# A fused two-layer transformer: layer 0's causal mask by GpSimd's select, expert weights by three DMAs, ScalarE's table first, new orders

## The chip, the cores and the metric

The kernel runs on the 8 cores of one Trainium2 chip, each core with two of the 16 batch elements and no exchange between cores. The metric is the device time of the slowest core, in microseconds (us), as the median of several runs. The five engines of a core are TensorE (PE, matmuls, with its weight loads shown as PEld), VectorE (DVE), ScalarE (ACT), GpSimd (POOL) and SyncE (SP, which here only issues DMAs).

## The reference

Two layers act on x of shape (16, 256, 256): for each layer, xn = layernorm(x) and x = x + attention(xn) + ffn(xn). Both attentions have 16 heads of 16 columns, a causal mask and a softmax; layer 1's turns q and k by rotary tables.

Layer 0's ffn takes its weights from a table of 16 numbers by index:

```python
w = lut[idx]                                  # gate, up: (688, 256); down: (256, 688)
h = silu(xn @ gate.T) * (xn @ up.T);  y = h @ down.T
```

Layer 1's ffn is a mixture of 8 experts of 176 hidden columns, of which each row uses the two likeliest, beside a shared expert of 352:

```python
probs = softmax(xf @ gate_w.T); topk_p, topk_i = top_k(probs, 2)
comb = (one_hot(topk_i, 8) * topk_p[..., None]).sum(1)
h = silu(xf @ w1[e].T) * (xf @ w2[e].T)       # every expert e
y = sum_e comb[:, e] * (h_e @ w3[e].T)        # plus the shared expert
```

## The kernel before

Every f32 product is done as three products of fp32r halves (high by high, high by low, low by high; lines 565 to 567). So each weight piece and each activation is split: ACT copies the high half (HI, WHI, ROTHI), and DVE or POOL subtracts it for the low one (LO, WLO, ROTLO, H).

The work is cut into named steps kind:r:j. r is 0 and 1 for layer 0 of the core's two batch elements and 2 and 3 for layer 1. ORDERS holds one hand-readable list of steps for each engine and for SP's queue, and every engine goes through its own list in order, with semaphores between them. So a step that waits holds up all that stands behind it in its list.

- Beginning: SP loads x, the uint16 indices (four chunks, CHUNKS), the table (lut), the identity and layer 0's qkv weights. DIFF subtracts neighbouring table entries. BIT (line 871) takes one bit of each index, VALUE (ACT, line 776) makes the eight pair candidates out of bit 0, and seven SELECTs (DVE, line 879, a predicated copy) for a chunk choose among them by the other three bits. WHI and WLO split the result. G:0:4 and what follows need chunk 3.
- LNS and LNN are the layernorm, X the transposes of xn, QK and V the projections. QK's result is split (line 891) and the four stacks STK of rows for the score products go through DMAs, 24 for an element.
- Attention: MAX makes the scores once, MXM adds the mask by a product of the identity and a mask tile, and DVE reduces the maxima (lines 983, 984). NM turns them into rows. ST makes the scores again, transposed and less the maximum; in layer 0 STM adds the mask in the same way (line 664), in layer 1 it isn't added, and POOL's affine_select sets the masked exponentials to zero instead (line 1079). ACT's exponential reads them into one of four prob buffers (line 828). PV is the product with the values, TR and OT the way back, PROJ the output projection.
- ffn: G is one tile of 128 hidden columns, with ACT's tanh (line 846) and DVE's two gate products (1015, 1022); H is its split, D the down product, YP, YF and YA the sums. G may be two tiles ahead of DVE.
- Expert weights: LT finds the two likeliest experts, CT transposes the weights (with a low half for the owner product), KEEP writes eight rows to DRAM, SPREAD reads them back onto 128 partitions. Hidden columns 128 to 175 of all experts make up tiles of their own, which have several owners; CB (line 616) makes their weights by a product with an owner matrix (ESEL loads it) and ACT copies them (line 817). POOL's G step multiplies the hidden tile by its weights (line 1089).
- PSUM: all units of UNIT_KINDS take the two bank pairs pair a and pair b in turn, in PE's order, so a unit waits until the one two before it has been read. WARM is eight bf16 products of zeros that keep PE busy.

## Time and profile before

| | |
|---|---|
| median of 3 runs | 221.26 us (221.09 to 221.67) |
| profiled execution | 221.16 us, span on its slowest core 219.2 us |
| spans of the 8 cores | 216.0 to 219.2 us |
| busy: PE, PEld, DVE, ACT, POOL | 191.8, 164.8, 159.5, 131.1, 95.2 us |
| mean granted clock of PE | 0.977 |
| DMA | 19.05 MB in 10,276 packets |

The span runs from the first to the last instruction of the profiled core; the rest of the execution's time lies around it. Busy times are unions of instruction spans. Matmuls are pipelined, with modelled ends, so that a row's duration is longer than the time for which it holds PE; the chain of waits shows the latter. A wait is named by the line that ended it.

### The profile page before, as it was taken

How to read it: one execution, taken by the hardware profiler on the slowest of the kernel's cores; microseconds unless marked ns; L12 is line 12 of the kernel's file. 1: busy time of each engine (PE TensorE's matmuls, PEld its weight loads, DVE VectorE, ACT ScalarE, POOL GpSimd, SP SyncE). 2: the span in 40 equal slices, each digit the busy share in tenths (PEclk: the TensorE clock that was granted, in tenths of full speed). 3: DMA queues.
4: the chain of work that ended last, by engine and by line, in shares of the span. 5: the costliest groups of instructions: out<-in, count | busy, mean ns of one | idle time of the engine just before them, and what ended most of it. 6: DMA issues, size and time to landing. Idle time of an engine off the chain costs nothing.

```text
span 219.2 us, 4589 instructions; the slowest of 8 cores (216.0 to 219.2 us)
## 1 busy us (share of the span) xinstructions
PE 191.8 (87%) x1706; PEld 164.8 (75%) x1706; DVE 159.5 (73%) x314; ACT 131.1 (60%) x224; POOL 95.2 (43%) x97
## 2 busy tenths in 40 slices
PE   0376399998999999989998999899999999999993
PEld 0366387685588977779997778778869988889993
DVE  2389998999999998367599654986387674544663
ACT  0699981988998857856637512537623635654040
POOL 5104014310441337363964995674981144343220
PEclk9999757999999999999999999999999999999999
DMA  4860456602653001999503576002653005000001
GB/s 107 245 217 0 67 95 104 171 4 38 106 88 62 4 0 13 252 263 320 168 21 54 91 240 142 7 3 43 103 95 56 3 2 194 2 0 3 28 20 48
DMA packets 10276, 19.05 MB, mean 87 GB/s; under 512 B 2560, under 2 KB 3984, under 8 KB 10000
## 3 DMA queue, kind: packets, MB, share of 16 engines
q1 hardware_dynamic: 10176, 18.68, 35.9%
q8 instruction: 13, 0.21, 0.4%
q0 software_dynamic: 80, 0.10, 0.2%
q14 instruction: 7, 0.06, 0.1%
HBM read 11.87 MB, written 0.54 MB: 57 GB/s over the span
## 4 chain that ended last, share of the span: by engine, by line
PE 51%; DVE 18%; issue 4%; ACT 2%; SPq 2%; DMA 1%; POOL 1%; DVEq 0%
PE gu L565 5%; PE gu L566 5%; PE gu L567 5%; PE acc L565 4%; DVE values L879 4%; PE pv L681 4%; PE acc L567 3%; PE acc L566 3%; DVE mx L984 3%; PE pairb L655 3%; PE paira L655 2%; PE paira L627 2%; SPq L502 2%; DVE mx L983 2%; PE pv L684 1%
## 5 line engine op out<-in xcount | busy, mean ns | idle before, releaser
L879 DVE COPY_PREDICATED values<-bits,values 128x1024 f32<-128x1024 uint16 (+1 forms) x28 | 38.0, 1387 | 1.5 <-ACT values L776 1.0
L565 PE MATMUL gu<-xT,wG 128*128 128x256 f32 x112 | 32.6, 291 | 0.1
L566 PE MATMUL gu<-xT,wG 128*128 128x256 f32 x112 | 31.6, 282 | 0.0
L567 PE MATMUL gu<-xT,wG 128*128 128x256 f32 x112 | 31.5, 281 | 0.0
L1059 POOL TENSOR_TENSOR hs<-hb,hs 128x256 fp32r<-128x256 f32 (+1 forms) x18 | 16.2, 903 | 30.4 <-ACT hs L855 30.3
L855 ACT CAST hs<-hb 128x256 fp32r<-128x256 f32 (+1 forms) x40 | 16.1, 406 | 19.5 <-POOL hb L1089 9.5
L1089 POOL TENSOR_TENSOR hb<-hb,combB 128x256 f32<-128x256 f32 x22 | 16.5, 754 | 23.2 <-DVE hb L1022 22.3
L1027 DVE TENSOR_TENSOR hs<-hb,hs 128x256 fp32r<-128x256 f32 x22 | 11.5, 528 | 18.2 <-ACT hs L855 18.2
L1015 DVE SCALAR_TENSOR_TENSOR th<-th,gu 128x256 f32<-128x256 f32 (+1 forms) x40 | 16.5, 413 | 10.4 <-ACT th L846 10.2
L776 ACT ACTIVATE values<-bits,lut,lutd 128x1024 f32<-128x1024 uint16 x16 | 18.7, 1231 | 7.1 <-DVE bits L871 5.4
L565 PEld LDWEIGHTS gu<-xT,wG 128*128 128x128 f32 x112 | 21.1, 188 | 1.2 <-DVE hb L1022 0.6
L846 ACT ACTIVATE th<-gu 128x256 f32<-128x256 f32 (+1 forms) x40 | 15.2, 382 | 11.4 <-PE gu L567 11.3
L566 PEld LDWEIGHTS gu<-xT,wG 128*128 128x128 f32 x112 | 21.1, 188 | 0.0
L567 PEld LDWEIGHTS gu<-xT,wG 128*128 128x128 f32 x112 | 21.1, 188 | 0.0
L776 ACT ACTIVATE values<-bit0b,lut,lutd 128x1024 f32<-128x1024 uint16 (+1 forms) x16 | 20.6, 1332 | 0.0
L1053 POOL TENSOR_TENSOR wG<-rawG,wG 128x1024 fp32r<-128x1024 f32 x7 | 16.7, 2385 | 4.0 <-ACT wG L766 4.0
L1046 POOL TENSOR_TENSOR wA<-values,wA 128x1024 fp32r<-128x1024 f32 (+1 forms) x3 | 7.4, 2451 | 25.2 <-ACT wA L781 25.0
L828 ACT ACTIVATE prob<-pairb 128x768 f32<-128x768 f32 x17 | 13.8, 811 | 7.0 <-PE pairb L655 3.6
L1022 DVE SCALAR_TENSOR_TENSOR hb<-th,gu 128x256 f32<-128x256 f32 (+1 forms) x40 | 16.8, 421 | 1.4
L565 PE MATMUL acc<-wA,hs 128*128 128x256 f32 x56 | 16.8, 301 | 1.0 <-POOL hs L1059 0.4
L711 PE MATMUL paira<-ident,xn 128*128 128x128 f32 x12 | 2.8, 380 | 14.9 <-DVE xn L937 14.9
L567 PE MATMUL acc<-wA,hs 128*128 128x256 f32 x56 | 15.7, 280 | 0.0
(192 smaller groups left out, 579.3 us busy)
## 6 DMA issues: line engine op xcount, KB each, us to landing
stk<-split SPq DMA_DIRECT2D x96, 64.0 KB, 2.4
rawG<-w_lin SPq DMA_DIRECT2D x7, 512.0 KB, 11.4
rawA<-w_lin SPq DMA_DIRECT2D x8, 256.0 KB, 5.1
combB<-comb_kept SPq DMA_DIRECT2D x2, 1024.0 KB, 6.6
rawQ<-w_lin SPq DMA_DIRECT2D x1, 776.0 KB, 4.5
idx<-idx SPq DMA_DIRECT2D x3, 256.0 KB, 7.0
rawB<-w_lin SPq DMA_DIRECT2D x1, 768.0 KB, 8.7
xt<-x_in SPq DMA_DIRECT2D x2, 256.0 KB, 5.0
```

The lines of the kernel that those rows point to most:

```text
L565: pe.matmul(out, lhs(0), rhs(0), start=start, stop=False, **more)
L566: pe.matmul(out, lhs(0), rhs(1), start=False, stop=False, **more)
L567: return pe.matmul(out, lhs(1), rhs(0), start=False, stop=stop, **more)
L776: act.activation(value_of(r, j), bit_of(r, 0), ACT.Identity, scale=lutd[:, j:j + 1], bias=lut[:, 2 * j:2 * j + 1]).then_inc(value_done, 1)
L846: act.activation(th[rows, g % 2, :], gu[g % 2][rows, 0, :], ACT.Tanh, scale=0.5).then_inc(tanh_done, 1)
L855: act.copy(hs[rows, g % 3, 0, :], hb[rows, g % 2, :]).then_inc(h_hi, 1)
L879: dve.copy_predicated(value_of(r, kept), bit_of(r, bit), value_of(r, other)).then_inc(select_done, 1)
L1015: dve.scalar_tensor_tensor(th[rows, g % 2, :], th[rows, g % 2, :], 1.0, gu[g % 2][rows, 0, :], ALU.add, ALU.mult)\
L1022: dve.scalar_tensor_tensor(hb[rows, g % 2, :], th[rows, g % 2, :], 0.5, up_of(g, r, j), ALU.mult, ALU.mult).then_inc(hid_done, 1)
L1053: pool.tensor_tensor(piece(r, 1), raw_piece(r), piece(r, 0).bitcast(F32), ALU.subtract)\
L1059: pool.tensor_tensor(hs[rows, g % 3, 1, :], hb[rows, g % 2, :], hs[rows, g % 3, 0, :].bitcast(F32), ALU.subtract).then_inc(h_lo["pool"], 1)
L1089: pool.tensor_tensor(hb[:, g % 2, :], hb[:, g % 2, :], combB[:, j - TS, :], ALU.mult).then_inc(weighted, 1)
```

## The change

- Layer 0 no longer adds the mask to the transposed scores (STM and the second mask tile are gone); POOL's affine_select masks its exponentials too, and PV waits for it.
- The columns 128 to 175 of the experts are laid out so that each of the three shared tiles holds 16 columns of every expert. One tile of weights then serves all three, and it comes by a DMA; CB, ESEL and the low half of comb are gone. The other weights come by two DMAs of four experts each, with a semaphore for each of the three.
- ACT runs one Exp before its first step, so that its table is loaded there.
- The loads of the beginning are steps of SP's order (XL, IDX, LUT, IDENT, MASKS, ROPE), and qkv0 is loaded and split as two pieces, qk0 and v0.
- All orders are new. WARM waits for the PV products before it to be read.

```diff
 N_GPIECE, N_DPIECE = NF[1] // 2, NF[1] // 2
-PIECES = [("qkv0", "act", "dve"), ("wo0", "act", "dve"), ("qkv1", "act", "dve"),
...
     "sp": """
-        LOAD:qkv0 LOAD:wo0 STK:0:0 STK:0:1 STK:0:2 STK:0:3 LOAD:qkv1 NM:0:0 NM:0:1 STK:1:0 STK:1:1 STK:1:2 STK:1:3
...
-        LOAD:wo1 LOAD:gu1_3 LOAD:dn1_5 LOAD:dn1_2 LOAD:dn1_3 LOAD:dn1_6 STK:2:0 KEEP:2 STK:2:1 SPREAD:2 STK:2:2
-        STK:2:3 LOAD:dn1_4 NM:2:0 NM:2:1 STK:3:0 STK:3:1 STK:3:2 STK:3:3 NM:3:0 KEEP:3 SPREAD:3 NM:3:1 OUT:2 OUT:3
+        IDX:0 LUT XL:0 XL:1 LOAD:qk0 MASKS IDENT IDX:1 LOAD:v0 IDX:2 IDX:3 LOAD:qkv1 STK:0:0 STK:0:1 STK:0:2 STK:0:3
+        NM:0:0 NM:0:1 STK:1:0 STK:1:1 LOAD:wo0 STK:1:2 NM:1:0 STK:1:3 NM:1:1 LOAD:dn1_3 LOAD:gu1_0 LOAD:gu1_1
+        LOAD:dn1_0 LOAD:dn1_1 LOAD:gu1_2 ROPE LOAD:dn1_4 LOAD:dn1_6 LOAD:gu1_5 LOAD:gu1_6 LOAD:gu1_4 LOAD:gu1_3
+        LOAD:dn1_5 LOAD:dn1_2 STK:2:0 KEEP:2 STK:2:1 SPREAD:2:0 STK:2:2 STK:2:3 SPREAD:2:1 NM:2:0 STK:3:0 NM:2:1
+        SPREAD:2:2 STK:3:1 STK:3:2 STK:3:3 NM:3:0 LOAD:wo1 KEEP:3 SPREAD:3:0 SPREAD:3:1 SPREAD:3:2 NM:3:1 OUT:2
...
     "pe": """
-        X:0 WARM:11 WARM:7 WARM:4 QK:0 WARM:0 X:1 WARM:3 V:0 MAX:0:0 MAX:0:1 MXM:0:0 WARM:13 WARM:5 MXM:0:1 MAX:0:2
-        MXM:0:2 MAX:0:3 WARM:10 MXM:0:3 WARM:6 MAX:0:4 G:0:0 MXM:0:4 MAX:0:5 MXM:0:5 WARM:2 MAX:0:6 MXM:0:6 MAX:0:7
-        MXM:0:7 NM:0:0 QK:1 NM:0:1 G:0:1 ST:0:0 ST:0:1 STM:0:0 STM:0:1 ST:0:2 STM:0:2 ST:0:3 STM:0:3 PV:0:0 ST:0:4
...
-        PV:1:0 OT:0 D:1:0 D:1:1 ST:1:2 ST:1:3 STM:1:2 STM:1:3 G:0:4 ST:1:4 ST:1:5 STM:1:4 G:0:5 STM:1:5 PV:1:1
...
+        X:0 QK:0 V:0 X:1 WARM:5 WARM:13 MAX:0:0 MXM:0:0 MAX:0:1 MXM:0:1 WARM:7 MAX:0:2 MXM:0:2 MAX:0:3 MXM:0:3 G:0:0
+        NM:0:0 MAX:0:4 MXM:0:4 WARM:8 MAX:0:5 MXM:0:5 WARM:3 MAX:0:6 MXM:0:6 MAX:0:7 MXM:0:7 QK:1 NM:0:1 WARM:4
+        ST:0:0 ST:0:1 D:0:0 ST:0:2 ST:0:3 ST:0:4 ST:0:5 PV:0:0 G:0:1 MAX:1:0 MXM:1:0 ST:0:6 PV:0:1 MAX:1:1 MXM:1:1
+        PV:0:2 MAX:1:2 MXM:1:2 MAX:1:3 MXM:1:3 G:0:2 NM:1:0 G:0:3 ST:0:7 MAX:1:4 MXM:1:4 G:1:0 D:0:1 MAX:1:5 ST:1:0
+        MXM:1:5 PV:0:3 G:1:1 D:0:2 ST:1:1 MAX:1:6 MXM:1:6 G:1:2 V:1 D:0:3 MAX:1:7 MXM:1:7 TR:0 PV:1:0 NM:1:1 G:1:3
+        ST:1:2 ST:1:3 D:1:0 G:0:4 ST:1:4 ST:1:5 D:1:1 D:1:2 G:0:5 OT:0 D:1:3 PV:1:1 ST:1:6 ST:1:7 PV:1:2 PROJ:0
+        D:0:4 PV:1:3 D:0:5 WARM:6 TR:1 G:1:4 OT:1 G:1:5 X:2 PROJ:1 QK:2 WARM:2 D:1:4 G:2:0 D:1:5 G:2:1 WARM:10
...
     "dve": """
...
-        BIT:1:3 SELECT:1:3 SELECT:1:4 MAX:0:0 MAX:0:1 MAX:0:2 BIT:2:0 SELECT:1:5 MAX:0:3 SELECT:1:6 MAX:0:4 MAX:0:5
-        MAX:0:6 MAX:0:7 BIT:2:1 BIT:2:2 SELECT:2:0 SELECT:2:1 BIT:2:3 BIT:3:0 QK:1 SELECT:2:2 SELECT:2:3 SELECT:2:4
-        SELECT:2:5 SELECT:2:6 BIT:3:1 BIT:3:2 G:0:0 MAX:1:0 G:0:1 MAX:1:1 BIT:3:3 SELECT:3:0 MAX:1:2 MAX:1:3 G:0:2
-        G:0:3 MAX:1:4 MAX:1:5 SELECT:3:1 G:1:0 SELECT:3:2 MAX:1:6 SELECT:3:3 MAX:1:7 SELECT:3:4 G:1:1 SELECT:3:5
...
+        LNN:1 SELECT:0:3 SELECT:0:4 SELECT:0:5 QK:0 SELECT:0:6 BIT:1:1 LO:v0 BIT:1:2 BIT:1:3 BIT:2:0 SELECT:1:0
+        SELECT:1:1 SELECT:1:2 SELECT:1:3 X:1 MAX:0:0 MAX:0:1 SELECT:1:4 MAX:0:2 MAX:0:3 SELECT:1:5 SELECT:1:6
+        MAX:0:4 BIT:2:1 MAX:0:5 MAX:0:6 SELECT:2:0 SELECT:2:1 MAX:0:7 G:0:0 QK:1 SELECT:2:2 BIT:2:2 BIT:2:3
+        SELECT:2:3 BIT:3:0 SELECT:2:4 SELECT:2:5 SELECT:2:6 BIT:3:1 MAX:1:0 BIT:3:2 BIT:3:3 G:0:1 MAX:1:1 MAX:1:2
+        MAX:1:3 SELECT:3:0 G:0:2 SELECT:3:1 G:0:3 MAX:1:4 SELECT:3:2 G:1:0 MAX:1:5 SELECT:3:3 SELECT:3:4 MAX:1:6
+        SELECT:3:5 SELECT:3:6 MAX:1:7 G:1:1 YP:0 TR:0 G:1:2 G:1:3 G:0:4 LO:wo0 OT:0 G:0:5 YP:1 YA:0 LO:qkv1 YF:0
...
     "pool": """
-        LNS:0 LNS:1 WLO:0 WLO:1 WLO:2 H:0:0 H:0:1 H:0:2 H:0:3 H:1:0 H:1:1 WLO:3 H:1:2 H:1:3 LO:gu1_0 H:0:4 H:0:5
-        LO:dn1_0 LNS:2 LO:gu1_1 H:1:4 LO:gu1_2 H:1:5 ESEL ROT:2 H:2:0 LNS:3 H:2:1 H:2:2 LO:dn1_1 LO:gu1_3 LO:dn1_2
...
-        G:3:9 G:3:10 G:3:11 G:3:12 G:3:13
+        LNS:0 LNS:1 WLO:0 WLO:1 H:0:0 ST:0:0 ST:0:1 ST:0:2 ST:0:3 ST:0:4 ST:0:5 WLO:2 H:0:1 H:0:2 ST:0:6 ST:0:7
+        ST:1:0 H:0:3 ST:1:1 H:1:0 WLO:3 H:1:1 ST:1:2 H:1:2 H:1:3 ST:1:3 ST:1:4 ST:1:5 H:0:4 LO:gu1_0 ST:1:6 ST:1:7
+        H:0:5 LO:dn1_3 LNS:2 LO:gu1_1 H:1:4 LO:dn1_1 LO:dn1_0 H:1:5 ROT:2 H:2:0 LNS:3 H:2:1 LO:gu1_2 LO:gu1_3 H:2:2
...
                     sp.dma_start(raw_piece(r), dram[:, col:col + width]).then_inc(piece_loaded[r], 16)
-                    if r == "wo0":
-                        load_rest()
+                elif kind == "XL":
+                    sp.dma_start(xt[:, r, :, :], dram_batch(x_in, r)).then_inc(x_loaded[r], 16)
+                elif kind == "IDX":
+                    sp.dma_start(idx_of(r), idx0[:, 0, IDX_AT[r]:IDX_AT[r] + WIDTH[r]]).then_inc(idx_loaded[r], 16)
+                elif kind == "LUT":
+                    sp.dma_start(lut[:, :], lut_in.partition_broadcast(P)).then_inc(table_loaded, 16)
+                elif kind == "IDENT":
+                    sp.dma_start(ident[:, :], ident_in).then_inc(ident_loaded, 16)
+                elif kind == "MASKS":
+                    sp.dma_start(identb[:, :].bitcast(U16), masks_in[:, 0:P]).then_inc(masks_loaded, 16)
+                    sp.dma_start(maskb[:, :].bitcast(U16), masks_in[:, P:2 * P]).then_inc(masks_loaded, 16)
+                elif kind == "ROPE":
+                    sp.dma_start(rope[:, :, :], rope_in).then_inc(const_loaded, 16)
+                    sp.dma_start(iota[:, :], iota_in).then_inc(const_loaded, 16)
...
                 elif kind == "KEEP":
-                    sp.wait_ge(comb_rows_done, r - B + 1)
-                    sp.dma_start(comb_kept[r - B], comb_rows).then_inc(comb_in_dram, 16)
+                    unit_read(sp, ("CT", r, None))
+                    sp.dma_start(comb_kept[r - B], comb_rows[:, :]).then_inc(comb_in_dram, 16)
                 elif kind == "SPREAD":
 
-                    sp.wait_ge(comb_in_dram, 16 * (r - B + 1))
-                    sp.wait_ge(qk_lo, 1)
+                    if j == 0:
+                        sp.wait_ge(comb_in_dram, 16 * (r - B + 1))
+                        sp.wait_ge(qk_lo, 1)
+                    done = TS + NE // 2 * (j + 1) if j < 2 else NF[1]
                     if r > B:
-                        sp.wait_ge(weighted, TE * (r - B))
-                    sp.dma_start(combB[:, 0:NE, :], comb_kept[r - B].partition_broadcast(P)).then_inc(comb_spread, 16)
+                        sp.wait_ge(weighted, TE * (r - B - 1) + done - TS)
+                    if j < 2:
+                        part = slice(NE // 2 * j, NE // 2 * (j + 1))
+                        sp.dma_start(combB[:, part, :], comb_kept[r - B, part].partition_broadcast(P))\
+                            .then_inc(comb_spread[j], 16)
+                    else:
+                        sp.dma_start(combB[:, NE, :], comb_kept[r - B].unsqueeze(1).broadcast_to([NE, EPART, S]))\
+                            .then_inc(comb_spread[j], 16)
...
                     pe.wait_ge(comb_cleared, 1)
+                    wait(pe, pv_out, PV_BEFORE[s])
...
-                elif kind == "CB":
-
-                    banks_free(pe, s)
-                    if r == B:
-                        pe.wait_ge(esel_loaded, 16)
-                    unit_read(pe, ("CT", r, None))
-                    for x, t in enumerate(range(NE, TE)):
-                        mm = pe.matmul(banks(s)[:, x // 2, (x % 2) * S:(x % 2 + 1) * S], esel(t),
-                                       combT[0:40, :], start=True, stop=True)
                     mm.then_inc(unit_ready, 1)
...
-                elif kind == "STM":
-
-                    for r2 in range(2):
-                        diag = banks(("ST", r, j))[:, r2, P:3 * P].rearrange("p (a c) -> p a c", c=P)
-                        mm = pe.matmul(diag, identb[:, :], maskb[:, 1:2, :].broadcast_to([P, 2, P]), start=False,
-                                       stop=True, skip_group_check=True)
+                                           start=kb == 1, stop=True, skip_group_check=True)
                     mm.then_inc(unit_ready, 1)
...
-                    if r < B:
-                        unit_read(pe, ("ST", r, 2 * j))
-                        unit_read(pe, ("ST", r, 2 * j + 1))
-                    else:
-                        pe.wait_ge(masked, NPAIR * (r - B) + 2 * j + 2)
+                    pe.wait_ge(masked, NPAIR * r + 2 * j + 2)
...
+
+            act.wait_ge(neg_half_set, 1)
...
-                elif kind == "CB":
-                    unit_filled(act, s)
-                    wait(act, weighted, TE * (r - B))
-                    act.wait_ge(qk_lo, 1)
-                    act.copy(combB[:, NE:TE, :].rearrange("p a b -> p (a b)"),
-                             flat2(banks(s)[:, :, :])[:, 0:(TE - NE) * S]).then_inc(read_out(s), 1)
+                    act.copy(comb_rows[:, :], banks(s)[0:NE, 0, 0:S]).then_inc(read_out(s), 1)
...
                     for blk in range(BLK):
-                        for at in (0, 32):
-                            dve.scalar_tensor_tensor(comb[:, blk, at:at + NE], ex[:, blk, :], rsum[:, blk:blk + 1],
...
-                    dve.tensor_tensor(combT[32:40, :], banks(s)[32:40, 0, 0:S], combT[32:40, :].bitcast(F32),
-                                      ALU.subtract).then_inc(read_out(s), 1)
+                        dve.scalar_tensor_tensor(comb[:, blk, 0:NE], ex[:, blk, :], rsum[:, blk:blk + 1], sel1[:, blk, :],
+                                                 ALU.mult, ALU.mult).then_inc(comb_done, 1)
...
                     pool.wait_ge(hid_done, g + 1)
-                    if j == TS:
-                        pool.wait_ge(comb_spread, 16 * (r - B + 1))
-                    elif j == TS + NE:
-                        unit_read(pool, ("CB", r, None))
-                    pool.tensor_tensor(hb[:, g % 2, :], hb[:, g % 2, :], combB[:, j - TS, :], ALU.mult).then_inc(weighted, 1)
+                    if (j - TS) % (NE // 2) == 0:
+                        pool.wait_ge(comb_spread[(j - TS) // (NE // 2)], 16 * (r - B + 1))
+                    pool.tensor_tensor(hb[:, g % 2, :], hb[:, g % 2, :], combB[:, min(j - TS, NE), :], ALU.mult).then_inc(weighted, 1)
```

## Rows read from the trace of the kernel before

**Rows 1.** Busy time by stretch: stretch, length, each engine's busy us, granted clock, DMA.
```profile
0.00:20.00 20.00, 9.39 (x60) 8.84 (x60) 11.67 (x23) 12.61 (x12) 6.04 (x12) 1.00 0.52 156
20.00:40.00 20.00, 14.00 (x97) 11.80 (x96) 18.83 (x27) 14.59 (x16) 3.83 (x2) 0.74 0.51 83
...
50.00:82.00 32.00, 30.81 (x312) 24.46 (x312) 30.88 (x46) 26.98 (x40) 8.94 (x7) 1.00 0.31 51
...
82.00:107.20 25.20, 23.68 (x227) 20.67 (x227) 15.24 (x30) 18.11 (x35) 15.47 (x14) 1.00 0.74 212
...
125.00:216.00 91.00, 88.13 (x813) 77.19 (x811) 56.85 (x133) 39.96 (x92) 46.46 (x53) 1.00 0.25 58
```

**Rows 2.** The chain that ended last: start, us, what.
```profile
78.06 1.64 DVE values L879
```

**Rows 3.** Who PE waited for, 107.2 to 216 us: us, times, longest.
```profile
PE acc L565 <- POOL hs L1059: 0.4, 1, 0.4
PE pairb L606 <- DVE comb L973: 0.4, 1, 0.4
PE acc L565 <- POOL wA L1053: 0.4, 1, 0.4
```

**Rows 4.** Time line of DVE: start, us, what, [idle before and its releaser].
```profile
4.82 0.40 DVE L871 TENSOR_SCALAR bits<-idx 128x1024 uint16<-128x1024 uint16 x1
...
8.03 0.17 DVE L864 TENSOR_TENSOR lutd<-lut 128x8 f32<-128x8 f32 x1 [2.81 <-DMA lut<-lut_in]
...
21.18 1.21 DVE L891 TENSOR_TENSOR split<-pairb,split 128x1024 fp32r<-128x1024 f32 x1
...
35.21 0.42 DVE L983 TENSOR_REDUCE mx<-pairb 128x2 f32<-128x256 f32 x1 [1.04 <-PE pairb L636]
...
48.88 1.22 DVE L891 TENSOR_TENSOR split<-pairb,split 128x1024 fp32r<-128x1024 f32 x1 [0.41 <-ACT split L786]
...
107.23 1.22 DVE L902 TENSOR_TENSOR combB<-pairb,rope 128x1024 f32<-128x1024 f32 x1 [2.46 <-PE pairb L567]
...
112.62 0.69 DVE L1002 TENSOR_TENSOR xt<-xt,paira 128x512 f32<-128x512 f32 x1
```

**Rows 5.** Time line of ACT, its table load and first weight split.
```profile
5.30 1.28 ACT L776 ACT_TABLE_LOAD   x1 [5.30 <-DVE bits L871]
...
11.51 1.47 ACT L766 CAST wB<-rawB 128x1536 fp32r<-128x1536 f32 x1 [0.44 <-DMA rawB<-w_lin]
```

**Rows 6.** The chain, mask and owner products on PE.
```profile
92.20 0.22 PE pairb L664 x2
...
179.66 0.58 PE pairb L616 x3
```

**Rows 7.** Groups by line and form: count, busy us, mean ns, idle before.
```profile
L1079 POOL TENSOR_SCALAR_AFFINE_SELECT prob<-prob 128x512 f32<-128x512 f32 x16 | 10.4, 654 | 9.0 <-ACT prob L828 8.9
```

**Rows 8.** Time line of POOL.
```profile
64.65 0.74 POOL L1059 TENSOR_TENSOR hs<-hb,hs 128x256 fp32r<-128x256 f32 x1 [0.66 <-ACT hs L855]
...
71.33 1.80 POOL L1059 TENSOR_TENSOR hs<-hb,hs 128x256 fp32r<-128x256 f32 x1 [3.80 <-ACT hs L855]
...
91.86 2.39 POOL L1053 TENSOR_TENSOR wG<-rawG,wG 128x1024 fp32r<-128x1024 f32 x1 [1.24 <-ACT wG L766]
...
140.69 0.75 POOL L1079 TENSOR_SCALAR_AFFINE_SELECT prob<-prob 128x512 f32<-128x512 f32 x1 [1.11 <-ACT prob L828]
```

**Rows 9.** Time line of DVE, against rows 8.
```profile
70.96 1.61 DVE L879 COPY_PREDICATED values<-bits,values 128x1248 f32<-128x1248 uint16 x1
...
109.84 1.29 DVE L911 TENSOR_TENSOR split<-split,rope 128x512 f32<-128x512 f32 x2
...
140.24 1.74 DVE L911 TENSOR_TENSOR split<-split,rope 128x512 f32<-128x512 f32 x2
```

**Rows 10.** Time line of PE, one WARM block.
```profile
109.17 0.73 PE L576 MATMUL pv<-comb 128*128 128x160 bf16 x8
```

**Rows 11.** Time line of SP's queue.
```profile
86.00 0.33 SPq L525 DMA_DIRECT2D rawG<-w_lin  x1
```

168 lines of the change are left out of this document (66 added, 102 removed).

## The prediction

> **What bounds the kernel now.** I read the stages first (busy time by stretch), then the chain of waits, then the time lines of VectorE (DVE), GpSimd (POOL), ScalarE (ACT) and TensorE (PE). The stages [rows 1] show four regimes. In the first 40 us PE is idle for 16.6 us and partly runs at a granted clock of 0.74, so it isn't the bound; DVE waits for loads (8.3 us idle before 20) and is then full. From 50 to 82 us both are full: DVE 30.9 of 32.0 us, PE 30.8. The chain there goes through DVE's predicated copies (SELECT) [rows 2]: this stretch ends when DVE has expanded chunk 3 of the table weights. From 82 to 107 us DVE falls to 15.2 of 25.2 us and PE has 23.7: PE is the bound, with 1.5 us of waits. In layer 1, behind that, PE is busy 88.1 of the 91.0 us from 125 to 216: PE is the bound to the end, and the waits named on it are few and short [rows 3].
>
> So a product taken off PE is worth its issue time behind 82 us, and little between 50 and 82 us, where DVE's list, which the change leaves almost as it is, sets the end.
>
> **Part 1, the beginning (loads, table, split qkv0).** DVE first ran an index instruction at 4.82 us, and then waited until 8.03 for the 64-byte table that was issued third [rows 4]. Now the indices are issued first and the table second. It can't be used before two BITs behind the landed indices (about 5.2 us), nor later than 7.5 (one issue of 0.5 us earlier than before): DVE's first SELECT gains 0.5 to 2.8 us. ACT's table load (1.28 us) began at 5.30 and was over at 6.58 [rows 5], 1.45 us before the table came, so moving it first is worth nothing unless the table lands before 6.6 us. Exp and Tanh already alternate behind that one load, so I take one load again.
>
> The gain doesn't go through whole. Layer 0's QK weights have 1,280 KB in the queue up to their end (x twice, indices, their own 512 KB), against 1,344 KB before, so they land as before (ACT's split of them began at 11.51 on the load [rows 5]), and the identity for x's transposes now stands behind them. Following ACT's and DVE's new lists from there I estimate QK:0 no more than 0.3 us earlier and no more than 0.6 later, with no WARM products in front of it. The stack rows STK:0 left behind DVE's first L891, at 22.4 us (21.18 and 1.21 [rows 4]); now it is between 22.4 and 23.6. Meanwhile DVE does SELECTs that it had to do anyway. What is gained at the next fixed point, DVE's second L891 (end 50.10), is: the wait of 1.04 us at 35.21, which came from two WARM blocks between the first two MAX units (now in front of both); the order (three BITs of 0.4 less ahead of it, one gate pair of 0.8 more), 0.4; less 0.2 for one more instruction of the split LO. **Term: -1.2 us**, bounds -2.5 (all of the table's gain) and +0.8 (the stack rows late by 1.2, less 0.4).
>
> **Part 2, POOL's select in layer 0, 50 to 82 us.** Removed: ten of the sixteen pairs of mask products. By the chain one pair takes 0.22 us of PE [rows 6], ten are 2.2 us, but here DVE's list ends the stretch, so I count nothing. Added: ten POOL selects of 0.65 [rows 7], 6.5 us on an engine that was busy 8.9 of 32.0 us [rows 1]. New wait: PV waits for POOL instead of ACT's exponential. Behind a PV that waits stand the next MAX units (DVE's input) and, through the four prob buffers, ACT's next-but-one pair. The new order puts two more ST units and D:0:0 ahead of PV:0:0, about 1.5 us of cover against 0.65 us.
>
> The cost that the count hides is that POOL and DVE block one another. POOL's subtraction takes 0.74 us alone, but 1.80 where it began 0.37 us into a SELECT of 1.61: it ended 0.56 us behind it, so it had waited for nearly all of it. The reverse shows in layer 1: two DVE products that take 1.29 us took 1.74 with a POOL select beside them [rows 8, 9]. Right behind the second L891, DVE has five SELECTs with only four BITs between, just where the first four POOL selects fall; each gets in between two SELECTs, and the next SELECT then waits for the rest of it, up to 0.65. The other six mostly meet MAX and gate instructions, which read PSUM. Four by 0.25 to 0.65, plus one or two later: 1 to 3 us. **Term: +1.5 us**, bounds 0 (all fall beside MAX) and +6.5 (each holds DVE for its length).
>
> The Trainium skill (SBUF — State Buffer, Who interferes with whom) has this as an exclusive lock: a VectorE instruction with two SBUF inputs and a GpSimd instruction that reads SBUF exclude each other, and the first to start holds the pair for its whole length. The rows above agree. By this rule in its worst reading the term would be its upper bound; that is the first rival.
>
> **Part 3, 82 to 107 us.** Here PE is the bound. Removed: six mask pairs, 1.3 us. The order moves TR:0 and the 0.5 us it held PE; WARM:6 adds 0.7 (eight products, 0.73 [rows 10]) unless it lies in TR:1's wait, so 0.35. POOL gets six selects (3.9 us) beside 15.5 of 25.2 us of work: it fits, but LO:gu1_0 (2.39 us) now stands ahead of ST:1:6, ST:1:7 and H:0:5, so PV:1:3 and D:0:5 wait for a load that was only issued at 86.00 and whose LO began at 91.86 [rows 8, 11]. Chunk 3 must be ready before this load, so it moves with part 2. I charge 0.5 (bounds 0 and 2). Order: in DVE's list SELECT:3:6 now precedes MAX:1:7 and G:1:1 (1.9 us), which brings chunk 3 forward but G:1:1 back, so that G:1:3 waits: these cancel. -1.3 - 0.5 + 0.35 + 0.5 - 0.35 (waits of the 1.5 us that less PE work ahead lets lapse): **Term: -1.3 us**, bounds -2.7 and +1.0.
>
> **Part 4, the expert weights and layer 1.** The owner product goes: three matmuls hold PE for 0.58 us [rows 6], twice, 1.1 us, of which 1.0 taken; with it go ACT's two copies, two DVE comb products and DVE's combT subtraction per element. These engines have slack here; they count only where PE waited for comb (0.4) and for POOL's two pieces (0.8) [rows 3]: the new order puts G:2:2 and G:2:3 there, so I take half, 0.6. Each spread becomes three DMAs, four more SP issues in all of about 0.45, and the NM and STK:3 issues queue behind them; PE has G and D products as cover, and without it a landing is late by up to 0.9 us. Four WARM blocks come into PE's list behind QK:2 where one stood: three more of 0.73, 2.2 us. Three of them stand before VR:2, which can't start before DVE's YA:1 has read the same banks (112.62 and 0.69, 6.1 us behind QK:2's end, on which DVE's L902 began at 107.23 [rows 4]), and PE's other work ahead of VR:2 is now only 4.4 us: they fill a wait. But G:2:2, which filled it before, is pushed back: 0.4 net. **Term: -1.2 us** (1.0 + 0.6 - 0.4), bounds -2.5 and +1.2.
>
> **Sum.** -1.2 + 1.5 - 1.3 - 1.2 = -2.2 us. The profiled execution took 221.16 us (span 219.2 and 1.96 around it); the median of the runs is 221.26, which is the same within their spread. Forecast: 219.0 us.
>
> **The rivals.** *POOL's selects hold DVE back.* If each of the ten in part 2 keeps a SELECT waiting for its full 0.65, the term is 6.5 instead of 1.5 and the time 224.0; with 60% of that it is 221.4. It decides from 3.7 us on, where it eats the forecast. For it: the two pairs of rows above, and DVE with 1.1 us of slack. Against: half of DVE's time there is MAX and gates, and most POOL selects queue behind H and WLO:2, far from the five SELECTs. Chance 0.17.
> *Hidden anyway.* The stack rows come no earlier (term 1 zero) and the WARM blocks and the late LO:gu1_0 cost what they last (term 4 +0.2 instead of -1.2, term 3 -1.6 with its waits gone): 0 + 1.5 - 1.6 + 0.2, that is 221.3 us. For it: DVE's list up to chunk 3 is unchanged and full. Chance 0.15.
> *PE's products pay in full.* If the planner's order keeps PE fed through the whole, 16 pairs (3.5), the owner products (1.1) and part 1's order (0.4) give -5.0: 216.2 us. For it: PE is as full as DVE from 50 to 82; against: DVE's list can't shrink. Chance 0.18.
> *The forecast*, its own range 217.2 to 220.6: chance 0.50.
>
> **How the numbers follow.** A difference below 0.3% (0.66 us) can't be told from none. Faster: the forecast 0.49, the third rival 0.18, a fifth of the second 0.02: 0.69. Same: 0.10 of the second, 0.02 of the first, 0.01: 0.13. Slower: 0.15 of the first and 0.03 of the second: 0.18. The range leaves out the far half of the first rival (above 222.6) and the near half of the third (below 216.2): 216.2 to 222.6.
>
> **What would show each step.** Part 1: DVE's DIFF by 7.5 us; its second L891 ends near 48.9. Part 2: POOL selects in 50 to 62 us longer than 0.65, SELECTs longer than 1.32 beside them, and chunk 3's last SELECT, with 1.9 us of work moved behind it, near 80. Part 3: QK:2 ends near 106. Part 4: no L616; VR:2 about 6 us behind QK:2; the rest of layer 1 about 1 us shorter. The forecast is wrong if the second L891 ends later than 50, if POOL's selects last over 1.5 us on average and DVE's list ends behind 83, or if ACT loads tables more than once.

## The result, and the profile after

The changed kernel takes 224.69 us (median of 4 runs, 224.27 to 224.91) against 221.22 for the kernel before on the same chip: a ratio of 1.0151, 95% interval 1.0130 to 1.0172. It is slower by 3.5 us, where 2.2 us of gain were forecast. The time is that of the slowest of eight cores. Several differences below are smaller than the spread of the cores, so two more numbers are used: the mean of the eight cores' spans over a kernel's runs (before 217.1 to 217.4 us, after 220.75), and the mean over the eight cores of the profiled execution of three fixed points: the end of DVE's second split of Q and K, the end of the last SELECT (3:6), and the start of DVE's rope product behind QK:2.

Ratios and these means leave out runs in which one die was slowed and runs over 1.5% above their kernel's fastest, so the ratios of e3, e6, e7, e9 and e11 below, whose cores scatter, look better than their medians.

| mean over the cores, us | second split | last SELECT | behind QK:2 | end |
|---|---|---|---|---|
| before | 49.0 | 80.4 | 106.2 | 217.9 |
| after | 47.5 | 82.4 | 110.5 | 220.5 |

The profiled execution of after took 224.27 us, with a span of 222.5 on its slowest core, 6. The stages of that core, busy time by stretch with the columns of [rows 1]; the second stretch runs from the end of the second split to the end of the last SELECT, the third to the end of QK:2:

```profile
20.00:40.00 20.00, 14.12 (x108) 11.62 (x108) 19.36 (x27) 17.10 (x18) 2.47 (x1) 0.83 0.49 80
47.72:83.11 35.39, 32.09 (x276) 24.34 (x280) 33.29 (x41) 24.51 (x35) 19.14 (x15) 0.86 0.30 54
83.11:111.40 28.29, 26.03 (x256) 22.49 (x256) 17.72 (x36) 17.62 (x36) 20.04 (x22) 1.00 0.43 124
125.00:216.00 91.00, 88.73 (x822) 78.65 (x821) 60.48 (x137) 41.65 (x96) 48.67 (x54) 0.98 0.31 65
```

The stretch that [rows 1] gives as 50 to 82 us, with POOL at 8.9 us and a clock of 1.00, now lasts 35.4 us, with POOL at 19.1 and a clock of 0.86. Before, the same two points of the slowest core lay 31.3 us apart (50.10 and 81.44), and MAX:1:7 and G:1:1, 1.9 us of DVE, were still inside; now they are behind it. So about 6 us were lost here. DVE's time line answers to [rows 4] and [rows 9]:

```profile
4.97 0.17 DVE L837 TENSOR_TENSOR lutd<-lut 128x8 f32<-128x8 f32 x1 [0.59 <-DMA lut<-lut_in]
...
20.88 1.22 DVE L864 TENSOR_TENSOR split<-pairb,split 128x1024 fp32r<-128x1024 f32 x1
...
46.49 1.23 DVE L864 TENSOR_TENSOR split<-pairb,split 128x1024 fp32r<-128x1024 f32 x1
47.63 1.32 DVE L852 COPY_PREDICATED values<-bits,values 128x1024 f32<-128x1024 uint16 x1
48.84 0.75 DVE L844 TENSOR_SCALAR bits<-idx 128x1024 uint16<-128x1024 uint16 x2
49.51 1.76 DVE L852 COPY_PREDICATED values<-bits,values 128x1024 f32<-128x1024 uint16 x1
51.17 0.90 DVE L844 TENSOR_SCALAR bit0b<-idx 128x1248 uint16<-128x1248 uint16 x1
51.99 5.01 DVE L852 COPY_PREDICATED values<-bits,values 128x1024 f32<-128x1024 uint16 x3
...
58.64 2.61 DVE L844 TENSOR_SCALAR bits<-idx 128x1248 uint16<-128x1248 uint16 x2
...
64.40 0.43 DVE L951 TENSOR_REDUCE mx<-pairb 128x2 f32<-128x256 f32 x1 [0.50 <-PE pairb L625]
...
111.39 1.23 DVE L875 TENSOR_TENSOR combB<-pairb,rope 128x1024 f32<-128x1024 f32 x1 [2.25 <-PE pairb L565]
```

The table is used at 4.97 us instead of 8.03, and the second split ends at 47.72 instead of 50.10. Then the five SELECTs take 1.32, 1.76 and 5.01 (three), 8.1 us in all, where the kernel before took 6.66 for five with POOL idle beside them. The index instruction that took 0.47 there took 0.90, and the pair that took 0.88 took 2.61. DVE's time line of before, core 0:

```profile
48.01 0.47 DVE L871 TENSOR_SCALAR bit0b<-idx 128x1248 uint16<-128x1248 uint16 x1
...
50.02 6.66 DVE L879 COPY_PREDICATED values<-bits,values 128x1024 f32<-128x1024 uint16 x5
56.79 0.88 DVE L871 TENSOR_SCALAR bits<-idx 128x1248 uint16<-128x1248 uint16 x2
```

POOL's time line of after in the same stretch, which answers to [rows 8]:

```profile
49.35 4.85 POOL L1044 TENSOR_SCALAR_AFFINE_SELECT prob<-prob 128x512 f32<-128x512 f32 x4 [1.73 <-ACT prob L801]
54.44 3.02 POOL L1044 TENSOR_SCALAR_AFFINE_SELECT prob<-prob 128x512 f32<-128x512 f32 x2 [0.23 <-ACT prob L801]
58.16 2.35 POOL L1011 TENSOR_TENSOR wA<-values,wA 128x1024 fp32r<-128x1024 f32 x1 [0.71 <-ACT wA L761]
...
72.09 1.63 POOL L1044 TENSOR_SCALAR_AFFINE_SELECT prob<-prob 128x512 f32<-128x512 f32 x1 [1.19 <-ACT prob L801]
```

Six selects beside the SELECTs took 7.87 us, 1.31 each, twice the 0.65 of [rows 7]; over the whole kernel the group's mean rose from 654 to 834 ns (32 selects, 26.3 us). The blocking goes both ways: a select waits for the SELECT that runs, and the next SELECT waits for the select. The pair of index instructions at 58.64 met the subtraction WLO:2 (58.16, 2.35), which the new order put beside them. PE's waits between 47 and 64 us (us, times, longest), and the granted clock of three stretches (columns of [rows 1]):

```profile
PE pairb L616 <- DMA stk<-split: 1.4, 1, 1.4
PE pairb L616 <- DVE mx L952: 1.1, 2, 0.9
PE pairb L644 <- DVE split L864: 0.8, 1, 0.8
```

```profile
47.72:56.00 8.28, 6.25 (x62) 4.69 (x62) 8.02 (x8) 7.52 (x11) 6.41 (x6) 1.00 0.40 66
56.00:63.00 7.00, 5.91 (x54) 2.72 (x51) 6.86 (x11) 3.80 (x7) 4.26 (x3) 0.61 0.65 130
63.00:70.00 7.00, 6.98 (x42) 5.73 (x42) 5.79 (x9) 5.11 (x8) 0.99 (x2) 0.66 0.02 3
```

TensorE's clock fell to its lower level (1.2 GHz) for part of 47 to 69 us on all eight cores of after. On the eight of before it stayed at its upper level from 36 to 210 us. From 63 to 70 us PE is busy throughout (6.98 of 7.00) at a mean clock of 0.66, and the chain of waits, which had gone through DVE, runs through PE there. Behind 83 us the chain has this (start, us, what), and ACT's time line the wait behind it:

```profile
87.83 5.70 DMA rawG<-w_lin
93.67 0.83 issue
94.50 0.59 ACT oT L811
95.11 0.70 DVE oT L963
```

```profile
93.55 1.04 ACT L746 CAST wG<-rawG 128x1024 fp32r<-128x1024 f32 x1 [1.66 <-DMA rawG<-w_lin]
```

HI:gu1_0 now stands ahead of OT:0 in ACT's list, and its load was issued at 87.83 us: OT:0 waited for a weight that layer 0 doesn't need. Layer 1 did gain: from QK:2 to the end 110.0 us in the mean of the cores, against 111.7.

### The profile page after: what moved, and what is told of

Its sections match the earlier page's. It is cut to its first block, busy times and chain, and to the rows that moved or that the text cites. A ratio compares the mean times of both kernels' runs of the same rounds, so it can differ in the third digit from the quotient of the medians.

```text
span 222.5 us, 4543 instructions; the slowest of 8 cores (218.0 to 222.5 us)
## 1 busy us (share of the span) xinstructions
PE 189.5 (85%) x1668; PEld 162.6 (73%) x1668; DVE 165.4 (74%) x309; ACT 129.1 (58%) x222; POOL 109.3 (49%) x112
## 4 chain that ended last, share of the span: by engine, by line
PE 44%; DVE 13%; SPq 7%; DMA 4%; ACT 4%; issue 4%; DVEq 0%; ACTq 0%
DVE values L852 6%; PE gu L563 6%; SPq L480 5%; PE gu L564 5%; PE gu L565 5%; PE acc L563 3%; PE acc L564 3%; PE acc L565 3%; DMA rawG<-w_lin 3%; PE pairb L644 2%; PE pv L658 2%; DMA stk<-nmT 2%; DVE bits L844 1%; PE paira L563 1%; PE paira L625 1%
## 5 line engine op out<-in xcount | busy, mean ns | idle before, releaser
L852 DVE COPY_PREDICATED values<-bits,values 128x1024 f32<-128x1024 uint16 (+1 forms) x28 | 39.9, 1450 | 0.8
L1044 POOL TENSOR_SCALAR_AFFINE_SELECT prob<-prob 128x512 f32<-128x512 f32 x32 | 26.3, 834 | 17.6 <-ACT prob L801 17.5
L1024 POOL TENSOR_TENSOR hs<-hb,hs 128x256 fp32r<-128x256 f32 (+1 forms) x18 | 15.7, 870 | 18.0 <-ACT hs L828 17.9
L995 DVE TENSOR_TENSOR hs<-hb,hs 128x256 fp32r<-128x256 f32 x22 | 13.3, 603 | 14.5 <-ACT hs L828 14.4
L756 ACT ACTIVATE values<-bits,lut,lutd 128x1024 f32<-128x1024 uint16 x16 | 19.1, 1232 | 5.6 <-DVE lutd L837 2.9
L756 ACT ACTIVATE values<-bit0b,lut,lutd 128x1024 f32<-128x1024 uint16 (+1 forms) x16 | 20.7, 1330 | 1.0 <-issue 0.8
L801 ACT ACTIVATE prob<-pairb 128x768 f32<-128x768 f32 x18 | 14.6, 810 | 9.5 <-PE pairb L644 9.4
L563 PE MATMUL acc<-wA,hs 128*128 128x256 f32 x56 | 17.1, 305 | 0.1
L1011 POOL TENSOR_TENSOR wA<-values,wA 128x1024 fp32r<-128x1024 f32 (+1 forms) x3 | 6.6, 2201 | 20.1 <-ACT wA L761 19.2
L564 PE MATMUL acc<-wA,hs 128*128 128x256 f32 x56 | 15.9, 284 | 0.0
```

The lines of the kernel that those rows point to most:

```text
L563: pe.matmul(out, lhs(0), rhs(0), start=start, stop=False, **more)
L564: pe.matmul(out, lhs(0), rhs(1), start=False, stop=False, **more)
L756: act.activation(value_of(r, j), bit_of(r, 0), ACT.Identity, scale=lutd[:, j:j + 1], bias=lut[:, 2 * j:2 * j + 1]).then_inc(value_done, 1)
L852: dve.copy_predicated(value_of(r, kept), bit_of(r, bit), value_of(r, other)).then_inc(select_done, 1)
L1024: pool.tensor_tensor(hs[rows, g % 3, 1, :], hb[rows, g % 2, :], hs[rows, g % 3, 0, :].bitcast(F32), ALU.subtract).then_inc(h_lo["pool"], 1)
L1044: pool.affine_select(out=diag, in_=diag, compare_op=ALU.is_ge, fill=0.0, base=0, pattern=[[0, 4], [1, P]], channel_multiplier=-1).then_inc ...
```

## The experiments

Theories: **L**, POOL's selects and DVE's SELECTs and index instructions block one another; **W**, what costs is that PV waits for POOL; **O**, the new orders of layer 0 are worse in themselves; **K**, the fall of TensorE's clock is a good part of the loss. "Mean of the cores" is the mean of the spans as above.

**e1: the changed kernel, layer 0's mask back on PE.**
```diff
-  POOL: ST:0:0 ... ST:1:7
+  PE: STM:r:j right behind each ST:r:j of layer 0; PV waits for ACT's exponential
```


> The changed kernel, but layer 0's mask goes back to TensorE's mask products (16 pairs, 0.22 us each) and GpSimd's 16 selects of layer 0 go. Everything else of the change stays: the beginning, the new orders, the expert weights. Theory L (the selects and VectorE's copies and index instructions block one another, about 4.5 us) and theory W (what counts is that PV waits for GpSimd): the last predicated copy, which ended at 83.1 us, comes near 78 to 79, and the time is 218 to 220 us. Theory O (the new orders of layer 0 are what lost 6 us behind 47.7 us, the selects only look guilty): the added products make it no better, 223.5 to 226 us.

223.17 us (222.03 to 224.43), ratio 1.0112 (1.0050 to 1.0174); mean of the cores 218.7. Neither forecast came: the mean falls by 2.1 us, the slowest core by less. From the second split to the last SELECT it takes 31.5 us instead of 34.9. The last SELECT ends at 80.5 instead of 82.4, but QK:2 only 0.6 earlier. Part of that was the experiment's own doing, see e13.

**e2: the kernel before with POOL's select in layer 0, and nothing else.**
```diff
-  PE: STM:0:0 ... STM:1:7
+  POOL: WLO:1 ST:0:0 ... ST:0:5 WLO:2 ST:0:6 ST:0:7 H:0:0 ...
```


> The kernel before with one part of the change alone: layer 0's mask by GpSimd's select, TensorE's mask products of layer 0 gone; TensorE's, ScalarE's and VectorE's orders as before. Theories L and W: 224.5 to 227 us, with the last predicated copy, which ended at 81.4, at 85 to 87. Theory O: 220.5 to 222 us, since the selects are hidden.

225.81 us, ratio 1.0229 (1.0189 to 1.0268); the last SELECT ends at 83.8 in the mean, not as late as the 85 to 87 expected. The time is as L and W forecast: this part alone costs 4.8 us, more than the whole change. Time lines of POOL, DVE and PE on core 4:

```profile
49.33 7.87 POOL L1064 TENSOR_SCALAR_AFFINE_SELECT prob<-prob 128x512 f32<-128x512 f32 x6 [7.23 <-ACT prob L813]
```

```profile
47.66 7.42 DVE L864 COPY_PREDICATED values<-bits,values 128x1024 f32<-128x1024 uint16 x5
55.19 1.52 DVE L856 TENSOR_SCALAR bits<-idx 128x1248 uint16<-128x1248 uint16 x2
...
58.83 0.43 DVE L968 TENSOR_REDUCE mx<-paira 128x2 f32<-128x256 f32 x1 [1.34 <-PE paira L633]
...
61.88 0.43 DVE L968 TENSOR_REDUCE mx<-pairb 128x2 f32<-128x256 f32 x1 [1.25 <-PE pairb L633]
```

```profile
52.40 1.08 PE L666 MATMUL pv<-prob,vaug 128*32 128x256 f32 x8 [1.98 <-POOL prob L1064]
```

Read together: POOL's selects last twice as long beside the SELECTs, so PV waits 1.98 us for them; behind PV stand the MAX units, so DVE then waits 1.34 and 1.25 us for its input. DVE is hit twice, once by the blocking and once by its late input.

**e4b and e5b: the blocking alone, and the wait alone**, both in the kernel before with its mask products.
```diff
 e4b  POOL, at e2's 16 places
+  affine_select(out=idle tile, in_=ident four times), nobody waits for it
 e5b  POOL, at the same places
+  memset(320 elements), memset(256 elements); PV waits for them
```


> The kernel before, with its mask products and its orders, and GpSimd runs 16 extra selects of 512 elements at the places where the select-only kernel (225.8 us) had its real ones. They read the identity matrix four times over and write a tile that nobody reads, so PV waits for nothing new: the blocking is there, the wait is not. Theory L (selects and VectorE's instructions block one another): 224 to 227 us, single predicated copies above 1.7 us in 50 to 62 us. Theory W (PV's wait for GpSimd): 220.5 to 222 us.

> The kernel before, with its mask products and its orders, and at the same 16 places GpSimd does two fills (320 and 256 elements a partition, 0.65 us together by the fills of before) that read nothing; PV waits for them as it waits for the select in the select-only kernel: the wait is there, reading is not. Theory L: 220.5 to 222.5 us, copies not longer than before. Theory W: 224 to 227 us. If fills stretch VectorE too, the run doesn't tell the two apart, and the one before it decides.

e4b: 224.70 us, ratio 1.0190 (1.0150 to 1.0231), mean of the cores 220.8. e5b: 222.12 us, ratio 1.0063 (1.0038 to 1.0087), mean 217.95. Time lines of DVE (first fence e4b, core 1; second e5b, core 7):

```profile
48.79 7.45 DVE L882 COPY_PREDICATED values<-bits,values 128x1024 f32<-128x1024 uint16 x5
56.34 1.52 DVE L874 TENSOR_SCALAR bits<-idx 128x1248 uint16<-128x1248 uint16 x2
```

```profile
48.33 6.64 DVE L878 COPY_PREDICATED values<-bits,values 128x1024 f32<-128x1024 uint16 x5
55.08 1.13 DVE L870 TENSOR_SCALAR bits<-idx 128x1248 uint16<-128x1248 uint16 x2
```

With a select that nobody waits for, five SELECTs take 7.45 us as in e2; with fills, 6.64. In e4b the 16 dummy selects took 1.04 us each, and POOL's other work queued behind them: one hidden-split subtraction H started right behind a dummy and took 2.04 us (before has one of 1.80, [rows 8]). Both times are as L forecast. L is shown: the blocking, with what queues behind it on POOL, costs 3.7 us of the mean (217.1 to 220.8) without any new wait of PV, the wait 0.8 us without blocking. The two make 4.5 us; in e2, where the late select is also the one that PV waits for, the mean rose by 5.2. The same two in the changed kernel (e4, e5) did not fit into SBUF and gave no result.

**e8: the changed kernel with PE kept busy.**
```diff
  PE: ... WARM:4 +WARM:20 ... G:0:1 +WARM:21 +WARM:22 ... PV:0:1 +WARM:23 +WARM:24 ... MXM:1:2 +WARM:25
```


> The changed kernel with six more WARM blocks (0.73 us each at full clock) in TensorE's list where it waits between 47 and 63 us: one behind WARM:4, two behind G:0:1, two behind PV:0:1, one behind MXM:1:2. Theory K (the fall of the granted clock to 0.50 at 55 to 69 us, which all eight cores of the changed kernel show and none of the kernel before, is a good part of the loss): the clock stays at 1.00 there, and the time falls by 1.5 to 3 us, to 221.7 to 223.2. Theory L alone (VectorE's list sets the end of this stretch in any case): 224 to 225.5 us, with the clock held or not.

223.83 us, ratio 1.0130 (1.0094 to 1.0166); mean of the cores 219.9. The clock stayed at its upper level from 47 to 69 us on six cores and fell shortly on two. The time lies between the two forecasts: K has the sign and misses the size. The mean gains 0.9 us, but not in this stretch: in the profile it is 34.8 us from the second split to the last SELECT, against 34.9. The six blocks take PE's time themselves, so what the fall alone costs stays open, and where the 0.9 us come from is not shown.

**e3: POOL's select for row 1 only.**
```diff
  e1, but row 1's STM off PE and ST:1:0 ... ST:1:7 on POOL
```


> The changed kernel with the mask of row 0 by TensorE's products and that of row 1 by GpSimd's select. Theory L says that the harm is in row 0's eight selects, which fall beside VectorE's five predicated copies behind the second split: the time comes near that of the kernel with all masks on TensorE (223.2 us, 218.7 in the mean of its cores), 221.5 to 223 us. If every select costs alike, half of the 2.1 us that separate the two in the mean of the cores stays: 223.5 to 224.5 us.

221.78 us, ratio 1.0019 (0.9980 to 1.0058); mean of the cores 216.7. As L forecast: row 1's selects, which come behind the crowded SELECTs, don't cost. Against e1's products (218.7) they even save 2.0 us of the mean in this order, while row 0's eight cost 4.0 (216.7 against 220.75).

**e6: the expert weights alone, in the kernel before.**
```diff
-  CB:r on PE and ACT, CT on DVE, second half of comb; SP: SPREAD:r
+  SP: SPREAD:r:0 STK:r:2 STK:r:3 SPREAD:r:1 ... SPREAD:r:2
```


> The kernel before with the change's fourth part alone: three DMAs spread the expert weights, no owner product, no second half of comb; its steps are taken out of before's orders and nothing else is moved. The prediction's term is -1.2 us (bounds -2.5 and +1.2), so 219.8 us; if these products were hidden, 220.7 to 221.3 us.

222.41 us, ratio 1.0061 (1.0033 to 1.0089), above both forecasts, with none of the 1.2 us; from QK:2 to the end 111.8 us, as before. A wait of PE that before doesn't have (core 7; us, times, longest) goes with it:

```profile
PE paira L647 <- DMA stk<-nmT: 2.2, 1, 2.2
```

The row of negated maxima that ST:2:0 needs is queued on SP behind the additional spreads. On the eight cores this wait is 0.2 to 2.6 us, 1.5 in the mean: the products had been taken off PE, and PE waited instead. In after the same wait is 1.6 us on core 6, 1.3 on core 0 and missing on the others.

**e7 and e9: new ends, old middle.** e7 has after's orders up to QK:1 and from QK:2 on, and those of the kernel before between them, with mask products; e9 mends four waits in it.
```diff
 e9  PE:  ... WARM:3 +WARM:20 ... D:0:4 +WARM:21 D:0:5
     POOL: -LO:gu1_0 H:0:5   +H:0:5 LO:gu1_0
     SP:  -SPREAD:2:1 NM:2:0  +NM:2:0 SPREAD:2:1
```


> The changed kernel with layer 0's mask by TensorE's products, the new orders up to layer 0's second QK unit and from layer 1's first QK unit on, and the old orders of the kernel before between the two. Theory O (the new orders between 48 and 110 us are themselves worse than the old by 3 to 4 us, the select costs the rest): the beginning's 1.5 us and layer 1's 1.5 to 2.5 us are kept, 217 to 218.5 us. If instead the time between is lost to something that the new beginning causes (transfers, TensorE's clock), 219.5 to 222 us.

> The kernel with the new orders at both ends and the old ones between, with four repairs of waits in which its TensorE clock fell at 41 and 96 us: one WARM block more behind WARM:3, one ahead of D:0:5, GpSimd's LO:gu1_0 behind H:0:5, and NM:2:0 ahead of SPREAD:2:1 on the DMA queue. Its cores without a fall of the clock took 216.7 to 218 us. Theory K: no core's clock falls between 30 and 110 us and the time is 217.5 to 219.5 us, under both kernels. If the falls were only a sign of something else, 221 us or more.

e7: 225.10 us, ratio 1.0155 (1.0093 to 1.0218), mean of the cores 219.1; above both cases, and nearer to the second. On its slowest core PE waited for the subtraction H:0:5, which stood on POOL behind LO:gu1_0, and then ran on at the lower clock (PE's time line and a stretch with the columns of [rows 1], core 4; on core 1, without the fall, the clock of this stretch is 1.00):

```profile
100.46 0.41 PE L564 MATMUL acc<-wC,hs 48*128 48x256 f32 x1 [1.51 <-POOL hs L1036]
```

```profile
98.50:105.00 6.50, 4.41 (x31) 3.10 (x31) 1.70 (x6) 1.76 (x4) 2.50 (x3) 0.67 0.03 11
```

e9: 221.09 us, ratio 0.9973 (0.9928 to 1.0017), mean of the cores 215.9, runs from 217.97 to 222.26. The median misses K's forecast. The mean is 1.3 us below before, and the best run beats it by 2.7; in the others one to three cores come late. In the profiled run, 218.40 us, no clock fell between 32 and 213 us. From QK:2 to the end it takes 108.6 us.

**e10 and e11: more WARM blocks**, in e3 and in e9, where PE waits for the maxima and the stack rows between 35 and 42 us.
```diff
 e10 (e3)  PE: ... +WARM:20 NM:0:0 ... WARM:3 +WARM:21 +WARM:22 MAX:0:6
 e11 (e9)  PE: ... +WARM:23 NM:0:0 ... WARM:20 +WARM:24 MAX:0:6
```


> The changed kernel with row 0's mask by TensorE's products and row 1's by GpSimd's select, and three more WARM blocks where TensorE waits for the maxima and the stack rows between 35 and 42 us (one ahead of NM:0:0, two behind WARM:3). The same kernel without these blocks took 221.8 us; its four cores whose clock fell to 0.50 at 41 us took 217.3 to 219.1 us, the other four 214.8 to 216.6. Theory K: no fall at 41 us, so 218 to 219.3 us, faster than both kernels. If the falls come whatever TensorE does there, 221 to 222.5 us.

> The repaired kernel with old orders between the new ends (mask by TensorE's products in both rows), with two more WARM blocks between 35 and 42 us. Theory K: 217.8 to 219 us, in every run as in the best of the kernel without them (217.97), and no more than 0.5 us from the kernel above, since row 1's selects cost no more than its products. If row 1's selects gain what its products took, the kernel above is 0.7 to 1.5 us faster than this one.

Missed: e10 223.75 us, ratio 1.0143 (1.0086 to 1.0199), runs from 220.43 to 226.09; e11 221.80, 0.9983 (0.9940 to 1.0026), from 218.82 to 228.36. In both profiles no clock fell between 32 and 213 us, and still three cores of e11 came late by about 2.5 us, from the second split on. Time lines of DVE and of POOL on its core 4, then of both on core 2:

```profile
43.70 4.70 DVE L865 COPY_PREDICATED values<-bits,values 128x1024 f32<-128x1024 uint16 x2
```

```profile
44.84 2.40 POOL L1024 TENSOR_TENSOR wC<-values,wC 128x1024 fp32r<-128x1024 f32 x1 [11.08 <-ACT wC L774]
```

```profile
42.24 2.54 DVE L865 COPY_PREDICATED values<-bits,values 128x1024 f32<-128x1024 uint16 x2
```

```profile
43.67 3.30 POOL L1024 TENSOR_TENSOR wC<-values,wC 128x1024 fp32r<-128x1024 f32 x1 [11.09 <-ACT wC L774]
```

On core 4 the subtraction WLO:1 came 1.14 us behind the start of the first of two SELECTs, while that one ran, and got in between: the second waited for it, 4.70 us for the two instead of 2.54. On core 2 it came 1.43 us behind that start, while the second ran, and waited itself. The lists are the same; 0.3 us decide who is first, and the core that loses holds up the whole time. This race came with the change's beginning: in the profiles the two SELECTs took 4.7 us on 8 of the 32 cores of e1, e3, e8 and e13 and on one core each of e7 and e10, on none of the 40 cores of before, e2, e4b, e5b and e6, and on none of after's eight.

**e12, e14: move the two SELECTs; e13: mask products in pairs.**
```diff
 e12 (e9), e14 (e3, one WARM more)  DVE: -SELECT:2:0 SELECT:2:1 MAX:0:7 G:0:0 QK:1
                                         +MAX:0:7 G:0:0 QK:1 SELECT:2:0 SELECT:2:1
 e13 (e1), e14  PE: -ST:r:0 STM:r:0 ST:r:1 STM:r:1   +ST:r:0 ST:r:1 STM:r:0 STM:r:1
```


> The repaired kernel with old orders between the new ends (221.1 us, its best run 218.0), and in VectorE's list SELECT:2:0 and SELECT:2:1 moved from in front of MAX:0:7 to behind QK:1, so that GpSimd's WLO:1 (2.2 to 2.4 us) has the time of MAX, the gate pair and the split beside it. If WLO:1 between two copies makes the late cores: no core's second split ends more than 1.5 us behind the mean of the cores, the slowest core comes within 2 us of the mean, and the time is 217.5 to 219 us, faster than both kernels. If the spread has other causes: 220 to 221.5 us.

> The changed kernel with layer 0's mask by TensorE's products, as in the first run, but each mask product one step behind the product it follows, in pairs as the kernel before has them. Theory L with K: the first run's loss in 80 to 110 us was the way the products stood; 220 to 222 us, and 217 to 217.7 in the mean of the cores (218.7 in the first run). Theory O: 218.3 or more in the mean of the cores, 222.5 to 224 us.

> The changed kernel with row 0's mask by TensorE's products (placed as in the run before), row 1's by GpSimd's select, one more WARM block behind WARM:3, and the two copies moved behind QK:1. If the two copies beside WLO:1 make the late cores: 217 to 219 us, faster than both kernels. If not: 220.5 to 222.5 us.

e12: 222.84 us, ratio 1.0103 (1.0065 to 1.0141). The cores are even now, as forecast: no second split over 0.7 us behind the mean, the slowest core 1.5 us above it in the mean of the runs. But the time rose, since DVE has nothing to do while it waits for QK:1 (2.54 us idle at 47.23 on core 2): the two SELECTs had filled that. e14: 223.50 us, 1.0128 (1.0092 to 1.0163), the same loss. e13: 222.56 us, ratio 1.0065 (1.0032 to 1.0098), mean of the cores 217.9 against e1's 218.7: the way the products stood cost 0.8 us. The mean lies between the two forecasts, the time is O's. The rest, 2.0 us above e9's 215.9, is what the new orders between the ends cost with the same mask; some of it is e9's repairs.

**e15, e16, e17: hold WLO:1 back instead.**
```diff
 e15 (e9), e16 (e14 with SELECT:2:0 and SELECT:2:1 back in their place), e17 (e11)
   POOL, ahead of WLO:1
+  wait_ge(select_done, 2 * 7 + 2)
```


> The repaired kernel with old orders between the new ends (221.1 us; its cores 214 to 217 us without a fall of the clock, 218 to 220 with one), and GpSimd's WLO:1 waits for VectorE's SELECT:2:1, so that it can't get in between the two copies and runs beside MAX:0:7, the gate pair and the second split. If the collision makes the late cores: no core's second split ends more than 1 us behind the mean, and the time is 217.5 to 219 us, faster than both kernels. If not: 220.5 to 222 us.

> The changed kernel with row 0's mask by TensorE's products, one step behind the product they follow, row 1's by GpSimd's select, one more WARM block behind WARM:3, and the same wait of WLO:1 for SELECT:2:1. If the collision makes the late cores: 217 to 219 us, faster than both kernels, and within 1 us of the run before. If not: 220 to 222.5 us.

> The kernel with old orders between the new ends and WLO:1 held back (219.7 us), with two more WARM blocks between 35 and 42 us (one ahead of NM:0:0, one ahead of MAX:0:6), as in the run that had them without holding WLO:1 back (221.8 us). If the fall at 41 us comes from TensorE's waits there: no core's clock falls, 217.7 to 218.8 us. If the blocks only delay TensorE: 219.5 to 220.5 us.

e15: 219.67 us, between its two forecasts, ratio 0.9939 (0.9913 to 0.9965), mean of the cores 215.8. e16: 220.45, its second forecast, ratio 0.9976 (0.9954 to 0.9999), mean 216.9. e17: 219.55 against 221.49 for before in its group, ratio 0.9906 (0.9876 to 0.9935), mean 216.5. The race is gone: the two SELECTs take 2.5 to 2.6 us on every core of all three. But in e15's profile one core's second split still ends 1.6 us behind the mean, where 1 was the most expected. The two late cores, 218.4 and 217.6 us, had a fall of the clock at 43 us (0.974 and 0.976 over the span, the others 0.982 to 0.984). In e17's no clock fell between 32 and 215 us, no second split ends over 0.5 us behind the mean, and its cores lie between 216.6 and 218.4. So race and fall together made the late cores; e17's blocks even the cores out and cost the mean about half a us. Its time is still that of its second forecast. e15 and e17 beat both kernels, with layer 0's mask on PE. In their profiles the gain lies behind QK:2 (108.5 and 109.9 us to the end, against 111.7): the second split ends at 48.0 and 48.7, against 48.0 to 49.0 in the five kernels with the old beginning. POOL's select for row 1 (e16) gave nothing on top. Parts of after's orders that e15 and e17 keep were made for another mask, so this is no bound.

## Why the prediction was wrong

**Part 1 (-1.2 us) came in the profiled execution, in part by luck.** The table was used at 4.97 us, slightly before the earliest time that I gave; ACT loads one table, at 0.79 us; DVE's wait of 1.04 us at 35 us is gone; the second split of the slowest core ended at 47.7, 1.2 earlier than forecast. From the start of DVE's first split to the end of its second it takes 26.4 to 26.8 us on after's cores, where it took 27.9 on seven cores of before and 28.9 on the slowest: that is the forecast's 1.2. But the first split doesn't start earlier (20.7 to 21.6 us in the mean of the cores of after and of the 13 experiments with its beginning, 20.1 to 21.0 in the five kernels with the old one), and the new beginning brought the race of e11 and falls of the clock between 41 and 47 us. On 14 of the 32 cores of e1, e3, e8 and e13, which have after's orders up to there, the same way took 27.8 to 29.4 us. Their second splits end at 48.4 to 49.3 in the mean, no earlier than in the four experiments with the old beginning (48.0 to 48.4). After's profile, at 47.5, had no such core.

**Part 2 (+1.5 us, bounds 0 and 6.5) is the step that failed.** It measured 5.4 us in the mean of the cores: from the second split to the last SELECT 34.9 us instead of 31.4, plus the 1.9 us that were moved out. With the mask back on PE in these orders (e1, e13) the stretch takes 31.5 us, with row 0's alone back (e3) 31.2. So 3.4 to 3.6 of the 5.4 us are the selects; about 2 stay without them and belong to the new order, part of them the three index instructions that part 1 had counted as gained, which come back here. DVE's list ended at 83.1 on the slowest core, behind the 83 that I had named as a sign of failure; the other half of that sign, selects of over 1.5 us on average, did not come (1.31 for the six). The forecast's term was "four by 0.25 to 0.65, plus one or two later: 1 to 3 us". What was missing in it:
- The blocking was priced in one direction, on the SELECTs, and their own loss (1.5 us on the five, 0.7 on two later pairs, on the slowest core) lies in that range. But it also doubled POOL's selects (1.31 us each), and held up what waits for them: PV in e2 and the MAX units behind PV.
- Index instructions were not counted: on the slowest core they lost 2.4 us, of which the pair that met WLO:2 lost 1.7. With the SELECTs' loss DVE's list there grew by about 4.5 us, and it was idle for 2.1 of 35.4 us, against 1.1 of 32.0.
- The granted clock was left out. It fell on every core while PE waited for stack rows and for maxima that DVE read late; what that cost is open, as the blocks that hold it up (e8) gave 0.9 us in all and nothing in this stretch.
- The cost of the order itself, about 2 us, had no term.

The Trainium skill (SBUF — State Buffer, Who interferes with whom) says of this lock that whoever issues first keeps the pair for the whole instruction and the other fully blocks, and it names tensor_scalar among the instructions that can take it. The rows agree on both: 4.70 us where WLO:1 was first and 3.30 for WLO:1 where the SELECTs were, and 2.61 for the pair of index instructions. The same section says that a VectorE instruction with two SBUF inputs is not held up by a GpSimd one that only writes; e5b agrees (five SELECTs 6.64 us beside fills).

**Part 3 (-1.3 us) failed by about 1.7.** From the last SELECT to QK:2 it took 28.1 us instead of 25.8 in the mean; with the 1.9 us of moved work taken off, 26.2, so 0.4 longer (an estimate, since that work is DVE's and PE sets this stretch), where six pairs of products and an order had been counted as gain. PE's own waits on the slowest core rose from 1.5 us to 2.3, where the sum had let 0.35 lapse. A mask pair was also read lightly: in the chain behind 82 us pairs take 0.22 and 0.32 us in turn, so that six are 1.6 us and not 1.3. I looked for the late LO:gu1_0 at PV:1:3 and D:0:5; it struck at OT:0, through ACT's HI:gu1_0 in front of it. That is read from the chain; no run moved HI:gu1_0 alone.

**Part 4 (-1.2 us): the size was near, the reason wrong.** Layer 1 is 1.7 us shorter in after, and 2.7 to 3.2 in most of the experiments that keep its orders (108.5 to 109.0 us from QK:2 to the end). In e17 it is 1.8. But the removed product, 1.0 of the term, gave nothing by itself (e6): the queue of SP, which I had covered with PE's other products, made PE wait up to 2.6 us. So the gain needs the order of layer 1 around it; which of its moves pays, and how much of it is then the product's, wasn't tried.

**The rivals.** The first, "POOL's selects hold DVE back", gave 224.0 us and a chance of 0.17; the time is 224.7, and the runs show its mechanism, but not its sum: ten SELECTs were not held for 0.65 us each, the index instructions lost more than the SELECTs, and about 2 us are the order's. That the number is so near is partly luck. Its point of decision, a term of 3.7 us, was passed. The range was cut at 222.6 because it left out the far half of this rival. Against it I had put that half of DVE's time is MAX and gate instructions; but the selects of row 0 don't spread over DVE's time. They come when ACT's exponentials come, right behind the second split, where DVE has only SELECTs and index instructions.

## What to carry to other kernels

A POOL instruction that reads SBUF, put beside a run of VectorE's predicated copies, can hold up both engines (in e2 six selects cost POOL 4.0 us and the SELECTs 0.8; in e11 one subtraction of 2.40 cost two SELECTs 2.2), and then all that is queued on POOL: before moving work to POOL, list what VectorE does at that very time, not on average. Where the time is that of the slowest core, look for pairs of instructions that race for the shared path: a wait that settles who is first (e15) took the median from e9's 221.09 us to 219.67. And a profile is one execution: in after's, in which no core lost the race, the beginning looks 0.9 to 1.8 us better than in the four experiments with the same steps. And an order made for one placement of the work isn't neutral when the placement changes: try a part of the change alone in the old order too.

## What the hardware showed that was not expected

- Six selects and five SELECTs shared their time nearly one by one: 7.87 us and 7.42, against 3.9 and 6.6 alone. POOL paid most.
- Fills on POOL left the SELECTs at 6.64 us for five, but a pair of index instructions beside them took 1.13 us instead of 0.88.
- Falls of the granted clock differ from core to core: in e7 the core with the longest time at the lower level behind 32 us took 223.2 us and the one without any there 216.7, in one execution of one program. Not all of this is the clock: the slow core had also lost the race (4.7 us for its two SELECTs, 2.5 on the other).
